# Three stages of a six-stage transformer kernel rearranged: attention's opening, the experts' weight split, and the mixture's waits

## The diff under test

In the opening, `load_split` and `bias_phase` of self-attention go away, and their work becomes part of `self_phase`: the first rows of x are loaded ahead of the weights, ScalarE makes the weights' high parts, VectorE the low ones, and the bias is built in two halves between the first unit's steps. The weights' fp32 copies lie in buffers that unit 0 uses later. In the experts, the weight split comes in four pieces, high by ScalarE and low by VectorE; the first products wait for two pieces only; gathered rows are waited for in halves; and the high part of the hidden layer comes from a second Gelu on ScalarE instead of a copy on VectorE. In the mixture, DN waits for half of the earlier sum at a time, two of VectorE's preparing steps are cut in halves, and the loop's body holds four tiles instead of two (three turns instead of six).

```diff
 # self-attention
-            load_split(nc, "attn0_weights", parts, [(ident[:, :], a["eye"]), (qmask[:, :], a["head_rows"])])
-            bias_phase(nc, a["bucket_onehot"], [a["L0_attn_rel_bias"], ...], bias)
-            self_phase(nc, "attn0", a["x"], x1, ident[:, :], {"qkv": qkv, "o": wo}, bias)
+            self_phase(nc, "attn0", a["x"], x1, ident[:, :], {"qkv": qkv, "o": wo}, bias, [... Wq, Wk, Wv, Wo], ...)
+        full = [probs[:, 2 * n:2 * n + 2, :, :].rearrange("p (c g) h k -> p c (g h k)", c=DC) for n in range(2)]
+        full += [vv[1][:, :, :], kT[1][:, :, :]]
 # SP, at the load of x
+                        if opening(U, 0):
+                            sp.dma_start(ident, plain[0]).then_inc(s_id, 16)
+                            load(0)
+                            load(1)
+                        elif opening(U, 1):
+                            load(2)
+                            load(3)
+                            for t, src in enumerate(tables_in):
+                                sp.dma_start(table[ROWS * t:ROWS * t + ROWS, :], src).then_inc(s_tab, 16)
+                            for i in range(2):
+                                sp.dma_start(onehot[:, 64 * i:64 * i + 64, :], onehot_in[:, 64 * i:64 * i + 64, :]).then_inc(s_oh[i], 16)
 # PE
+                    if opening(U, 0):
+                        if name == "LNT":
+                            pe.wait_ge(s_id, 16)
+                        elif name in ("QP0", "QP4", "VP1", "WO0"):
+                            if name == "VP1":
+                                make_bias(0)
+                            pe.wait_ge(s_wl[("QP0", "QP4", "VP1", "WO0").index(name)], 1)
+                        elif name == "VP0":
+                            make_bias(1)
 # ACT: make_high(0) ahead of XH, make_high(1..3) behind it; DVE: make_low(0), make_low(1) behind XL
+                    if opening(U, 0) and name == "X00":
+                        copy_qk(6, U)
+                        make_bias(1)
+                        hold(s_bias, P // KB)
+                        if opening(U, 0):
+                            if name in ("QE1", "QE2"):
+                                make_low(2 if name == "QE1" else 3)
+                            elif name == "QE4":
+                                split_tables()
+                            elif name == "QE5":
+                                make_bias(0)

 # experts
-                if k == 1 and half == 1 and nxt_expert:
-                    s.append(("SPW", 1 - u))
+                if half == 1 and nxt_expert:
+                    s.append(("SPW", 1 - u, k))
-        pre = [("GATHER", 0), ("LDW", 0), ("LDB", 0), ("SPW", 0), ("GT", 0, 0)]
+        pre = [("GATHER", 0), ("LDW", 0), ("LDB", 0), ("SPW", 0, 0), ("SPW", 0, 1), ("GT", 0, 0), ("SPW", 0, 2), ("SPW", 0, 3)]
-                        if half == 0:
-                            pe.wait_ge(s_g[u], 16 * NH * gathered(wk, u))
+                        pe.wait_ge(s_g[u][half], 16 * TC * gathered(wk, u))
-                                pe.wait_ge(s_wl, wk.count("EX", 0, 2))
+                                pe.wait_ge(s_wl, wk.count("EX", 0, 4) - 2)
 # PE, step Y
+                            if half == 0:
+                                pe.wait_ge(s_wl, wk.count("EX", 0, 4))
 # ACT
-                        nc.scalar.activation(hidden[f % 2][:, :], hps[f % 4][:, 0:TC * P], ACT.Gelu_apprx_tanh, ...)
+                        for to in (hidden[f % 2][:, :], hT[half][0][:, f, :].bitcast(F32R)):
+                            ins = nc.scalar.activation(to, hps[f % 4][:, 0:TC * P], ACT.Gelu_apprx_tanh, bias=b1[u][:, f:f + 1])
+                    elif k == "SPW":
+                        u, n = s[1:]
+                        if n == 0:
+                            act.wait_ge(s_w[u], 32 * loads_before(wk))
+                            wait(act, s_y, wk.count("Y", -1))
+                        full, parts = piece(n)
+                        nc.scalar.activation(parts[u][0].bitcast(F32R), full, ACT.Copy).then_inc(s_wh, 1)
 # DVE (GpSimd's SPW is dropped)
+                        nc.vector.tensor_tensor(parts[u][1].bitcast(F32R), full, parts[u][0], ALU.subtract).then_inc(s_wl, 1)
-                        nc.vector.tensor_copy(hT[half][0][:, f, :].bitcast(F32R), hidden[f % 2][:, :]).then_inc(s_hh, 1)

 # mixture
-        AHEAD = ("LN1", "LNV", "LN2", "LN3", "XT", "XS", "RT", "RTS", "RTK", "RTC")
+        AHEAD = ("LN1", "LNB", "LNV", "LN2", "LN3", "XT", "XS", "XSB", "RT", "RTS", "RTK", "RTC")
-        body = tile(1, True, True) + tile(0, True, True)
-        turns = (NT - 4) // 2
+        body = pair + pair
+        turns = (NT - 4) // 4
-                        wait(pe, s_h, wk.count(k, -1))
+                        wait(pe, s_hwhole, wk.count(k, -1))
 # PE, step DN
-                        pe.wait_ge(s_h, wk.count(k, 1))
-                        wait(pe, s_acc, wk.count(k))
+                        pe.wait_ge(s_hhigh, wk.count(k, 1))
                         for b in range(Q):
+                            if b % 2 == 0:
+                                wait(pe, s_acc, wk.count(k, -1, 2) + (b // 2 + 1))
                             for n, (h, w) in enumerate(((hT, wd_hi), (hT, wd_lo), (hT_lo, wd_hi))):
+                                if b == 0 and n == 2:
+                                    pe.wait_ge(s_h, wk.count(k, 1))
```

More of the change, by code:

```diff
@@ L707, with self_phase @@
     "QE7 C11-1 ST1-2 QP6 OH0-1 N02-1 X00 T02-1 QE6 OL0-1 N12-1 LDR0-1 VP3 X10 S1")
-def self_phase(nc, tag, x_in, x_out, ident, w, bias):
+def self_phase(nc, tag, x_in, x_out, ident, w, bias, w_in, plain, onehot_in, tables_in):
+    KB = 8
+    ROWS = 32
+    NT = ROWS * len(tables_in)
+    W3 = 3 * HEADS
     HD = 64
@@ L768, in self_phase @@
         vv = [sb(f"v{u}", [P, 2, HEADS * HD]) for u in range(2)]
-        prob = [sb(f"prob{g}", [P, GH, P]) for g in range(4)]
+        probs = sb("prob", [P, 4, GH, P])
+        prob = [probs[:, g, :, :] for g in range(4)]
         nmax = [sb(f"nmax{g}", [P, GH]) for g in range(4)]
@@ L774, in self_phase @@
         oT = [sb(f"oT_{part}", [P, OC, P]) for part in ("high", "low")]
+        onehot = sb("onehot", [NT, P, P], BF16)
+        table = sb("table", [NT, HEADS])
+        rest = [sb(f"rest{i}", [NT, HEADS]) for i in range(2)]
+        table_parts = sb("table_parts", [NT, 3, HEADS], BF16)
         s_ps = [[pb(f"s{g}{j}") for j in range(2)] for g in range(2)]
@@ L793, in self_phase @@
         s_var, s_rstd, s_ln = sem("variances_made"), sem("rstd_made"), sem("norms_made")
+        s_id, s_plain, s_tab = sem("identity_loaded"), sem("constants_loaded"), sem("bias_tables_loaded")
+        s_oh = [sem(f"onehot{i}_loaded") for i in range(2)]
+        s_w = [sem(f"weights{n}_loaded") for n in range(4)]
+        s_wh, s_wl = [sem(f"weight_highs{n}_made") for n in range(4)], [sem(f"weight_lows{n}_made") for n in range(4)]
+        s_split, s_bp, s_bias = sem("table_parts_made"), sem("bias_products_made"), sem("bias_summed")
         s_pow, s_stat, s_fence = sem("power_set"), sem("statistics_chain"), sem("fence")
@@ L797, in flat, with opening @@
             return t[:, :, :].rearrange("p c t -> p (c t)")
+        high = [w["qkv"][0][:, :, 1024 * n:1024 * n + 1024] for n in range(3)] + [w["o"][0][:, :, :]]
+        full = [probs[:, 2 * n:2 * n + 2, :, :].rearrange("p (c g) h k -> p c (g h k)", c=DC) for n in range(2)]
+        full += [vv[1][:, :, :], kT[1][:, :, :]]
+        low = [w["qkv"][1][:, :, 1024 * n:1024 * n + 1024] for n in range(3)] + [w["o"][1][:, :, :]]
+        def opening(U, r):
+            return U.i is None and U.r == r
         with nc.Block() as block:
@@ L801, in _, with load @@
             def _(sp):
+                def load(n):
+                    sp.dma_start(full[n], w_in[n].rearrange("(c p) n -> p c n", p=P)).then_inc(s_w[n], 16)
                 def emit(name, U):
@@ L852, in bank, with make_bias @@
                     return m_ps[bank_of(name, U)]
+                def make_bias(half):
+                    pe.wait_ge(s_split, 5)
+                    pe.wait_ge(s_oh[half], 16)
+                    for n in range(P // KB // 2 * half, P // KB // 2 * (half + 1)):
+                        wait(pe, s_bias, n - 1)
+                        for k in range(KB):
+                            mm = nc.tensor.matmul(bias_ps[n % 2][:, W3 * k:W3 * k + W3], onehot[:, KB * n + k, :],
+                                                  table_parts[:, :, :].rearrange("p n h -> p (n h)"), start=True, stop=True)
+                        mm.then_inc(s_bp, 1)
                 def emit(name, U):
                     u, k = U.u, name[0]
+                    if opening(U, 0):
[7 more added lines that the diff above has]
+                            make_bias(1)
                     if name in ("S0", "S1", "S2", "S3"):
@@ L929, in _, with make_high @@
             def _(act):
+                def make_high(n):
+                    act.wait_ge(s_w[n], 16)
```

(124 more changed lines are left out.)

12 lines of the change are left out of this document (6 added, 6 removed).

## What the kernel has to compute

```python
x = x + self_attention(layernorm(x))      # 16 heads of 64; scores + rel_bias[b1d] + h_bias[bh] + v_bias[bv]
x = x + cross_attention(layernorm(x), ctx, mask)
x = x + expert_choice(layernorm(x))       # each of 8 experts takes its 1024 best rows (k = N / E)
...   #   h = gelu(xin @ W1[e] + b1[e]);  out = (h @ W2[e] + b2[e]) * route_vals;  scatter-add to the rows
x = x + linear_attention(layernorm(x))
x = x + cross_attention(ctx, ctx, layernorm(x), mask)
x = x + mixture(layernorm(x))             # 8 of 16 experts for each row, and one shared
...   #   y = (silu(x @ w_gate[e]) * (x @ w_up[e])) @ w_down[e];  routed = sum over e of y * combine
```

## Where the time went without the edit

| what | value |
|---|---|
| median of three runs | 4596.15 us |
| the profiled execution, its own time | 4593.21 us |
| its span in the profile | 4591.5 us |
| TensorE busy | 4222.2 us (92%) |
| VectorE busy | 3167.4 us (69%) |
| ScalarE busy | 2183.4 us (48%) |
| GpSimd busy | 1483.6 us (32%) |
| mean granted clock of TensorE | 0.962 |

### Its profile

One profiled execution on the slowest core, in us unless ns is written; L12 is line 12 of the kernel. 1 busy time (PEld: TensorE's weight loads), 2 busy tenths in 40 slices (PEclk: granted clock), 3 DMA queues, 4 the chain that ended last, 5 costly groups with the idle time before them and its releaser, 6 DMA issues. The chain is left out here.

```text
span 4591.5 us, 113404 instructions
## 1 busy us (share of the span) xinstructions
PE 4222.2 (92%) x39304; PEld 3742.3 (82%) x39304; DVE 3167.4 (69%) x11561; ACT 2183.4 (48%) x5455; POOL 1483.6 (32%) x1514
## 2 busy tenths in 40 slices
PE   4999999999799999747999797999899999999999
PEld 4999999999688888636888696888788888888887
DVE  4555555554488888765777576999867767777776
ACT  2665566656466667401222354888643332323232
POOL 2222222222255555403654234888730000000000
PEclk9999999999899999856999898999999999999999
DMA  2000000000122222102332221222210000000000
GB/s 77 22 22 26 21 21 21 24 24 19 38 73 64 74 68 70 44 0 80 86 81 50 68 78 61 81 78 79 82 57 10 19 10 20 10 20 10 11 15 10
DMA packets 190319, 197.78 MB, mean 43 GB/s; under 512 B 18304, under 2 KB 180496, under 8 KB 189968
## 3 DMA queue, kind: packets, MB, share of 16 engines
q1 hardware_dynamic: 172912, 160.84, 11.5%
q0 software_dynamic: 17152, 33.57, 3.2%
HBM read 135.62 MB, written 58.72 MB: 42 GB/s over the span
## 5 line engine op out<-in xcount | busy, mean ns | idle before, releaser
L423 POOL TENSOR_TENSOR xattn_prob<-xattn_prob,xattn_nmax 128x512 f32<-128x512 f32 x512 | 533.6, 1053 | 334.8 <-DVE xattn_nmax L625 331.3
L625 DVE CUSTOM_DVE_ANT_0 xattn_prob<-xattn_s,xattn_maskadd 128x128 f32<-128x128 f32 x2048 | 454.7, 284 | 46.2 <-PE xattn_s L486 38.9
L586 ACT ACTIVATE xattn_probT<-xattn_t 128x512 f32<-128x512 f32 x512 | 306.0, 598 | 241.8 <-PE xattn_t L506 238.4
L2197 ACT ACTIVATE moe_hT<-moe_h 128x512 fp32r<-128x512 f32 x272 | 171.9, 632 | 495.4 <-DVE moe_h L2284 495.4
L936 ACT ACTIVATE attn_prob<-attn_prob,attn_nmax 128x128 f32<-128x128 f32 x1024 | 397.1, 397 | 17.8 <-DVE attn_nmax L976 17.8
L2299 DVE SCALAR_TENSOR_TENSOR moe_acc<-moe_d,moe_comb,moe_acc 128x256 f32<-128x256 f32 x960 | 397.0, 477 | 0.0
L834 POOL TENSOR_TENSOR attn_prob<-attn_prob,attn_rinv 128x512 f32<-128x512 f32 x256 | 259.7, 1040 | 402.1 <-DVE attn_rinv L982 402.1
L2157 PE MATMUL moe_d<-moe_wdown_high,moe_hT 128*128 128x256 f32 x1088 | 314.2, 289 | 32.1 <-DVE moe_acc L2299 30.0
L506 PE MATMUL xattn_t<-ident,xattn_prob 128*128 128x128 f32 x2048 | 327.8, 283 | 5.0 <-ACT xattn_probT L586 4.6
L572 ACT ACTIVATE xattn_prob<-xattn_prob 128x512 f32<-128x512 f32 x512 | 322.1, 629 | 8.8 <-POOL xattn_prob L423 8.8
L2286 DVE TENSOR_TENSOR moe_hT_lo<-moe_h,moe_hT 128x512 fp32r<-128x512 f32 x272 | 188.4, 693 | 189.9 <-ACT moe_hT L2197 189.9
(11 more groups left out here) (349 smaller groups left out, 13303.3 us busy)
## 6 DMA issues: line engine op xcount, KB each, us to landing
xattn_cs<-ctx SPq DMA_DIRECT2D x64, 256.0 KB, 3.3
x_after_xattn<-xattn_xout SPq DMA_DIRECT2D x128, 128.0 KB, 2.3
expert_w_full<-L_ffn_W SPq DMA_DIRECT2D x16, 1024.0 KB, 6.3
attn_xs<-x SPq DMA_DIRECT2D x32, 256.0 KB, 2.7
attn_xres<-x SPq DMA_DIRECT2D x64, 128.0 KB, 2.1
x_after_attn<-attn_xout SPq DMA_DIRECT2D x64, 128.0 KB, 1.7
xattn_xs<-x_after_attn SPq DMA_DIRECT2D x32, 256.0 KB, 2.7
xattn_maskraw<-mask_Bx1xSxS_ik SPq DMA_DIRECT2D x64, 128.0 KB, 2.2
```

The costliest lines, as they stand in the source:

```text
L423: nc.gpsimd.tensor_tensor(prob[g][:, hs, :], prob[g][:, hs, :], nmax[g][:, hs].unsqueeze(2).to_broadcast([P, 4, P]), ALU.subtract).then_in ...
L586: nc.scalar.activation(probT[g % 2][h][:, :, :].rearrange("p h q -> p (h q)"), t_ps[:, :], ACT.Copy).then_inc(s_ptc, 1)
L625: nc.vector.tensor_tensor_reduce(out=prob[g][:, head, :], in0=s_ps[g % 2][head // 4][:, P * (head % 4):P * (head % 4) + P], in1=maskadd[u] ...
```

## Forecast, written ahead of the run

TensorE was taken to set the time in all three places, so only its removed idle time counted: opening 40 + experts 26 + mixture 28 = 94 us, giving 4502 us, range 4476 to 4532.

## On the chip

Faster: a run takes 2.4% less time than it did.

The changed kernel takes 4487.33 us (median of four runs, 4484.88 to 4489.02) against 4595.86 us before (four runs, 4594.96 to 4596.32): 108.5 us less, a ratio of 0.9764 with a 95% interval of 0.9747 to 0.9781. The forecast was 4502 us, with 4476 to 4532 as the range.

What follows compares the result with a forecast made beforehand.

Steps and rivals of the forecast that it cites:

- Opening, 40 forecast: Self-attention's opening: first projection 54 us earlier, less 14 us charged for the bias, keeps 40 us.
- The first projection was put at 13 us: Opening: with x first and only the first matrix split, projections start at about 13 us instead of 66.99.
- The charge of 14 us for the bias: Opening: VectorE's reductions, TensorE's small products between projections and stalls around the first scores cost 14 us.
- Experts, 26 forecast: Experts: less TensorE waiting for low weights, hidden layer's low part and gathered rows, 15 + 6 + 5, about 26 us.
- waits for low weights: Experts: splitting weights in pieces, earlier and without GpSimd, takes nearly all of 17.0 us, counted as 15.
- About half: Experts: the split in pieces takes about half of TensorE's 11.0 us wait for the hidden layer's low part, 6 us.
- The half-gather, 5 forecast: Experts: waiting for half the gathered rows takes a third of TensorE's single 16.7 us wait, 5 us.
- Mixture, 28 forecast: Mixture: about 22 us less waiting for the sum and about 6 from fewer loop turns, together 28 us.
- The 22 us for the sum: Mixture: waiting for half a sum, with VectorE's preparations in shorter pieces, saves about 22 of 30.0 us.
- The 6 us for three loop turns: Mixture: three loop turns fewer save about 6 of 10.5 us idle in five places.
- The way to the slower side: Experts: ScalarE holds up TensorE some 8 us in each of 16 tiles, 128 us, about 4630 us; slower 0.03.

## Afterwards

### Why the prediction was right, and where its terms were off

The kernel went from 4595.86 to 4487.33 us because TensorE waits less in three stages that run one after the other: 37.5 us less in the opening of self-attention, where the first projection no longer stands behind the split of all weights and the bias; 37.0 in the experts, where the weights are split in pieces and no longer on GpSimd; 39.2 in the mixture, where the products out of the hidden layer wait for half a sum and VectorE's steps in front of that sum are shorter. About 5 us were lost again in unchanged stages. With the opening's change alone the kernel took 4565.3 us, so the other two are worth 78 us together, what their stages show. The forecast had 40, 26 and 28, in all 94 us and 4502 us; the direction, the three places and the sum within its range were right. The terms for the experts and the mixture were each 11 us too small; that the total was off by only 14 us is partly luck, as the opening's term was too large and the 5 us of loss were not foreseen.

- **Opening, 40 forecast, 37.5 measured.** The first projection was put at 13 us and starts at 13.16. The charge of 14 us for the bias came out as 16.3 (53.8 us of lead, 37.5 left). With the bias's products and sums left out, self-attention ended 12.4 us earlier still and routing 14.3, so most of that charge is the bias: in the traced executions some 9 us are its products and waits and at most about 3 us the clock, which is at half for 14.0 us of the stretch from 13 to 100 us instead of 8.2. The 37.5 is this execution's: five other kernels with the same opening gained 33 to 36 us there, with the clock at half for longer, and all six 33 us by the end of routing.
- **Experts, 26 forecast, 37.0 measured.** The main cause was named rightly: with the weights split as a whole again, on VectorE and GpSimd, the kernel took 4516.5 us, 29.2 above the one with the pieces (pieces and engines were undone together, so their shares stay open). The steps that missed are sizes. All 17.0 us of waits for low weights went, where 15 was forecast. "About half" of the 11.0 us of waits for the hidden layer should go; all of it went, since GpSimd's subtraction had been stopping VectorE, as these rows of the kernel before show (start and duration in us):

```profile
2162.32 9.85 DVE L1890 CAST expert_hT_high<-expert_hidden 128x512 fp32r<-128x512 f32 x1
...
2162.53 9.34 POOL L1776 TENSOR_TENSOR expert_w_low<-expert_w_full,expert_w_high 128x2048 fp32r<-128x2048 f32 x2
```

The same copy takes 0.42 us elsewhere. A step of VectorE on the hidden layer took 9.8 to 10.8 us at seven of the eight experts, and none over 0.7 us after. The second Gelu, which makes the hidden layer's high part on ScalarE, added nothing to that: with the copy back on VectorE the kernel took 4489.7 us, and the stage was equal to 0.4 us. The forecast left out the clock: from the first products on gathered rows to the last output it is granted 0.97 before and 0.99 after, worth 414.9 x 0.03 - 379.1 x 0.01, about 9 us. With 17.0, 11.0 and the 1.1 of the gather that makes 38, less 1.5 of a new wait for the rows' low part, against 37.0 measured. These are the two stretches, before and after (PE, PEld, DVE, ACT and POOL busy, granted clock, DMA):

```profile
2126.50:2541.40 414.90, 386.02 (x2432) 349.42 (x2432) 300.36 (x438) 106.92 (x161) 232.89 (x150) 0.97 0.35 76
```

```profile
2092.30:2471.40 379.10, 376.69 (x2432) 344.14 (x2432) 193.98 (x326) 208.26 (x319) 167.42 (x137) 0.99 0.38 84
```

- **The half-gather, 5 forecast, about 1 measured.** TensorE's wait for gathered rows went from 16.7 to 15.6 us only. It now waits for four gathers instead of eight, each some 1.25 us behind the last, which is worth the 5 us; but GpSimd issues the first gather 5.5 us behind the copy of the indices, which was 1.0 us before, and that took 4.5 us back:

```profile
2084.72 1.21 POOL L1822 DMA_INDIRECT expert_xg<-x_normed_for_experts,expert_idx_in  x1 [5.47 <-issue]
```

- **Mixture, 28 forecast, 39.2 measured.** The 22 us for the sum were taken from a wait row of 30.0 us, and this step failed in its size: such a row starts at a product's drawn end, some 0.16 us after the next product could have started. From start to start, the products behind the wait were late by 43 us before and 13 after, 30 us less. The 6 us for three loop turns agree with the trace (7.0 from start to start), but no kernel was timed with that part alone, nor with the products' new start on the hidden layer's high part alone. The forecast gave both means one price; each is needed. With the whole sum waited for, the kernel took 4505.8 us; with VectorE's steps uncut, 4513.4 us, of which about 10 us are six drops of the clock to half. Half sums alone leave TensorE waiting at the router's products; shorter steps alone leave it waiting for the second half of the sum.
- **The way to the slower side** was ScalarE with two Gelus holding up TensorE in the experts, by 8 us in each tile, a figure worked out from no row. It did not happen: ScalarE is busy 208 of 379 us there, and TensorE has no wait for the hidden layer.
- **What the forecast did not have** is the 4.5 us lost in cross-attention and routing. Their code is unchanged, and in the five other kernels with the same opening the loss was 0.2 to 3.2 us. In the first 24.5 us of cross-attention the granted clock is 0.86 before and 0.74 after, worth 24.5 x 0.12, about 3 us; the cause of the rest stays open.

### What to carry to other kernels

A wait of TensorE in such a profile is a lower bound (30 us in the rows here, 43 from start to start): where many short waits stand behind products that are drawn longer than their spacing, count start to start, and look whether the clock fell behind them, since each drop cost another 1.7 us here. Look also for a step that is far longer in one place than elsewhere (here 9.85 us instead of 0.42): what runs beside it may be the cost. In this mixture a finer wait without shorter pieces moved the stall to the next step, and shorter pieces without the finer wait left half of it. Work that the old kernel did ahead of a stage is not free when it is folded in: give it a price of its own, here 12 to 16 us for the bias, and test it by leaving it out.

### What the runs showed of the hardware

- GpSimd's subtractions of 128x2048 stopped VectorE: a copy of 128x8 took 8953 ns instead of 164, the length of two such subtractions (8.95 us); beside two others a copy of 128x512 took 9.85 us instead of 0.42, and a subtraction of 128x512 took 10.1 instead of 0.69.
- With VectorE's steps in the mixture uncut, TensorE's granted clock fell to half for 3.4 us behind two delays of 0.3 and 0.4 us (510 ns from start to start where 227 is undelayed, then 498 where 120 is) and 16 products of 16 columns. The same two delays stood in 14 tiles and the clock fell behind six, so it may fall behind short waits, and need not.
- The first gather of the experts started 1.0 us behind the index copy before, 5.5 to 5.9 us in the kernels with the new opening that make the bias, and 3.2 us in the one without the bias. The trace shows no semaphore for it ("issue"). The cause stays open.
